# Router logits as eight more columns of the first expert's products

**Profiler page.** One profiled execution on the slowest core, in us unless ns is written; L12 is line 12 of the kernel. 1 busy time (PEld: TensorE's weight loads), 2 busy tenths in 40 slices (PEclk: granted clock), 3 DMA queues, 4 the chain that ended last, 5 costly groups with the idle time before them and its releaser, 6 DMA issues.

```text
span 318.8 us, 5476 instructions; the slowest of 8 cores (317.8 to 318.8 us)
## 1 busy us (share of the span) xinstructions
PE 312.9 (98%) x2007; PEld 280.6 (88%) x2007; DVE 229.1 (72%) x411; ACT 215.8 (68%) x373; POOL 151.1 (47%) x112
## 2 busy tenths in 40 slices
PE   8999999999999999999999999999999999999996
PEld 8888899989989989888889999998988789898995
DVE  3698578665653754958988788888998558975754
ACT  3686776676675774668978687787776657956540
POOL 1347783295298296380734461544324543363410
PEclk9999999999999999999999999999999999999999
DMA  4833326727636537141240321304200524575601
GB/s 149 223 120 96 109 89 189 214 102 199 150 120 193 155 108 205 66 151 48 69 139 4 130 69 66 111 24 132 68 0 11 171 78 141 167 217 185 212 13 66
DMA packets 11456, 37.92 MB, mean 119 GB/s; under 512 B 1547, under 2 KB 1803, under 8 KB 11430
## 3 DMA queue, kind: packets, MB, share of 16 engines
q1 hardware_dynamic: 11286, 37.32, 38.4%
q10 hardware_dynamic: 144, 0.26, 0.3%
HBM read 37.05 MB, written 0.52 MB: 118 GB/s over the span
## 4 chain that ended last, share of the span: by engine, by line
PE 93%; DVE 4%; ACT 1%; issue 1%; POOL 0%
PE PS L138 20%; PE PS L140 19%; PE PS L139 19%; PE PS L377 13%; PE PS L1360 5%; PE PS L1386 2%; PE PS L425 2%; PE PS L1387 2%; PE PS L1389 2%; PE PS L1186 2%; PE PS L1276 2%; PE PS L1221 1%; DVE XN L1049 1%; PE PS L345 1%; PE PS L1339 1%; PE PS L1195 1%
## 5 line engine op out<-in xcount | busy, mean ns | idle before, releaser
L292 POOL TENSOR_TENSOR W_lo<-RAW,W_hi 128x1024 fp32r<-128x1024 f32 x37 | 90.1, 2438 | 68.1 <-ACT W_hi L287 66.6
L287 ACT ACTIVATE W_hi<-RAW 128x1024 fp32r<-128x1024 f32 x67 | 70.6, 1056 | 13.8 <-DMA RAW<-wd 6.1
L138 PE MATMUL PS<-XTh,W_hi 128*128 128x256 f32 x200 | 57.0, 285 | 0.1
L140 PE MATMUL PS<-XTh,W_lo 128*128 128x256 f32 x200 | 56.6, 283 | 0.0
L139 PE MATMUL PS<-XTl,W_hi 128*128 128x256 f32 x200 | 56.6, 283 | 0.0
L292 DVE TENSOR_TENSOR W_lo<-RAW,W_hi 128x1024 fp32r<-128x1024 f32 x30 | 39.8, 1330 | 15.0 <-ACT W_hi L287 14.6
L138 PEld LDWEIGHTS PS<-XTh,W_hi 128*128 128x128 f32 x200 | 38.3, 191 | 1.1 <-DVE XTl L361 0.5
L139 PEld LDWEIGHTS PS<-XTl,W_hi 128*128 128x128 f32 x200 | 38.3, 192 | 0.6
L140 PEld LDWEIGHTS PS<-XTh,W_lo 128*128 128x128 f32 x200 | 38.3, 192 | 0.0
L377 PE MATMUL PS<-W_hi,CTX_OR_PROBS 128*128 128x512 f32 x124 | 33.7, 396 | 0.0
L477 POOL TENSOR_TENSOR RK<-SSK,NHALF 128x4 f32<-128x4 f32 x16 | 20.2, 1262 | 24.6 <-DVE SSK L462 24.6
(11 more groups left out here) (195 smaller groups left out, 798.4 us busy)
## 6 DMA issues: line engine op xcount, KB each, us to landing
RAW<-wb SPq DMA_DIRECT2D x24, 512.0 KB, 4.4
RAW<-wd SPq DMA_DIRECT2D x20, 512.0 KB, 4.2
RAW<-wc SPq DMA_DIRECT2D x16, 512.0 KB, 4.0
RAW<-wkv SPq DMA_DIRECT2D x7, 512.0 KB, 5.5
RAW<-wkv SPq DMA_DIRECT2D x2, 256.0 KB, 3.0
X<-x SPq DMA_DIRECT2D x2, 256.0 KB, 6.4
RAW<-ctx_t ACTq DMA_DIRECT2D x1, 256.0 KB, 4.1
RAW<-wa SPq DMA_DIRECT2D x1, 256.0 KB, 3.9
```

The source lines that it names most:

```text
L138: nc.tensor.matmul(out, a_hi, b_hi, start=first, stop=False)
L140: return nc.tensor.matmul(out, a_lo, b_hi, start=False, stop=last)
L287: nc.scalar.activation(W_hi[:, i % RING, :], RAW[:, slot, :], ACT.Copy).then_inc(w_hi, 1)
L292: ops.tensor_tensor(W_lo[:, i % RING, :], RAW[:, raw_of(i)[0], :], f32(W_hi[:, i % RING, :]), ALU.subtract).then_inc(w_lo[LO_ON_VECTOR[i]], 1)
```

**Old kernel.**

| | before |
|---|---|
| time, median of 3 (lowest, highest) | 320.8 us (320.73, 321.14) |
| span of the profiled execution, slowest core | 318.8 us |
| spans of the 8 cores | 317.8 to 318.8 us |
| TensorE matmul busy | 312.9 us (98%) |
| VectorE / ScalarE / GpSimd busy | 229.1 / 215.8 / 151.1 us |
| chain that ended last, share of TensorE | 93% |
| mean granted TensorE clock, every core | 1.000 |

**Computes.**

```python
x = x + jnp.tanh(g_ffn[1]) * _L1_ffn_ref(_layernorm(x, axis=-1), ...)

def _L1_ffn_ref(x, gate_w, w1, b1, w2, b2, shared_w1, shared_b1, shared_w2, shared_b2):
    xf = x.reshape(-1, D)                       # D = 512, 256 rows on a core
    logits = xf @ gate_w                        # gate_w: 512 x 8
    top_logits, top_idx = jax.lax.top_k(logits, 2)
    top_gates = jax.nn.softmax(top_logits, axis=-1)
    gates = jnp.sum(jax.nn.one_hot(top_idx, E, dtype=xf.dtype) * top_gates[..., None], axis=1)
    h = gelu(jnp.einsum('nd,edh->neh', xf, w1) + b1)        # 256 hidden columns each
    out_e = jnp.einsum('neh,ehd->ned', h, w2) + b2
    routed = jnp.einsum('ne,ned->nd', gates, out_e)
    shared = gelu(xf @ shared_w1 + shared_b1) @ shared_w2 + shared_b2
    return (routed + shared).reshape(B, S, D)
```

**Patch.** The router weights' high and low parts are stored behind the first expert's weights, as columns 256 to 263 of each of its four chunks. That weight tile leaves the ring's slot for a buffer of its own (FIRST_W, in the place of values that are no longer needed), with rows of 264 columns for each chunk. The first expert's products and its bias product move 264 columns, so the logits of each row tile stand in columns 256 to 263 of its bank, rows on partitions. ScalarE copies these eight columns behind each GELU. The 16 logits products, the ScalarE copy of the 16x256 logits, the two transposes and VectorE's sum of high and low go away.

```diff
-        SQ_Q = sb("SQ_Q", [P, 2, HD + 1])
+        SQ_Q = sb("SQ_Q", [P, 2, HD + 5])
...
+        FIRST_COLS = GCOLS + E
+        FIRST_W = [V012[:, 0, k].rearrange("p c n -> p (c n)")[:, 0:DC * FIRST_COLS].rearrange("p (c n) -> p c n", c=DC)
+                   for k in range(2)]
...
         def parts(tile):
+            if tile == ("w1", 0):
+                return FIRST_W[0], FIRST_W[1]
             slot = TILE_AT[tile] % RING
...
-            nc.scalar.activation(W_hi[:, i % RING, :], RAW[:, slot, :], ACT.Copy).then_inc(w_hi, 1)
+            if TILES[i] == ("w1", 0):
+                nc.scalar.activation(FIRST_W[0][:, :, 0:GCOLS], RAW[:, slot, :].rearrange("p (c n) -> p c n", c=DC),
+                                     ACT.Copy).then_inc(w_hi, 1)
+            else:
+                nc.scalar.activation(W_hi[:, i % RING, :], RAW[:, slot, :], ACT.Copy).then_inc(w_hi, 1)
...
-        GW = KT[:, 4096:4096 + DC * 2 * E].rearrange("p (c e) -> p c e", c=DC)
-        GWh, GWl = GW[:, :, 0:E], GW[:, :, E:2 * E]
+        GWh, GWl = (FIRST_W[k][:, :, GCOLS:FIRST_COLS] for k in range(2))
...
-        ROW_BIAS = SQ_Q.rearrange("p j d -> p (j d)")[:, 0:GCOLS]
+        ROW_BIAS = SQ_Q.rearrange("p j d -> p (j d)")[:, 0:GCOLS + E]
...
+                        nc.gpsimd.memset(ROW_BIAS[:, GCOLS:GCOLS + E], 0.0).then_inc(e_bias, 1)
...
                         act.wait_ge(gate_ld, 64)
-                        act.wait_ge(s_mm, T * 7)
+                        act.wait_ge(pv_mm, 4)
                         nc.scalar.activation(GWh, GATE_RAW[:, :, :], ACT.Copy).then_inc(gate_hi, 1)
...
                     nc.scalar.activation(XN[:, t, 0:GCOLS], PS[:, FIRST_BANK[t], 0:GCOLS], ACT.Gelu).then_inc(e32, 1)
-                act.wait_ge(lgt_mm, 1)
-                nc.scalar.activation(LGT, PS[0:2 * E, GT_BANK, 0:N], ACT.Copy).then_inc(lgt, 1)
+                    nc.scalar.activation(LOG[:, t, :], PS[:, FIRST_BANK[t], GCOLS:FIRST_COLS], ACT.Copy).then_inc(lg_cp, 1)
...
-                    dve.wait_ge(lg_mm, 1)
+                    dve.wait_ge(lg_cp, T)
                     dve.wait_ge(tri, 2)
-                    stacked = PS[:, LG_BANK, 0:T * 2 * E].rearrange("p (t k e) -> p t e k", t=T, k=2)
-                    step(nc.vector.tensor_reduce(LOG, stacked, AX_X, ALU.add))
...
-                        nc.tensor.matmul(PS[:, FIRST_BANK[t], 0:GCOLS], ONES, ROW_BIAS, start=True, stop=False)
+                        nc.tensor.matmul(PS[:, FIRST_BANK[t], 0:FIRST_COLS], ONES, ROW_BIAS, start=True, stop=False)
...
                     for w in (wh, wl):
-                        nc.tensor.matmul(PS[:, FIRST_BANK[t], 0:GCOLS], stationary, w[:, c * GCOLS:(c + 1) * GCOLS],
-                                         start=False, stop=False)
+                        nc.tensor.matmul(PS[:, FIRST_BANK[t], 0:FIRST_COLS], stationary, w[:, c, :], start=False, stop=False)
...
-                        last = nc.tensor.matmul(PS[:, FIRST_BANK[t], 0:GCOLS], XTl[:, c, t * P:(t + 1) * P],
-                                                wh[:, c * GCOLS:(c + 1) * GCOLS], start=False, stop=c == DC - 1)
+                        last = nc.tensor.matmul(PS[:, FIRST_BANK[t], 0:FIRST_COLS], XTl[:, c, t * P:(t + 1) * P], wh[:, c, :],
+                                                start=False, stop=c == DC - 1)
...
                     pe.wait_ge(e32, T)
+                    pe.wait_ge(lg_cp, 1)
...
-                def logits(t):
-
-                    rows = slice(t * P, (t + 1) * P)
-                    for c in range(DC):
-                        for x in (XTh, XTl):
-                            last = nc.tensor.matmul(PS[0:2 * E, GT_BANK, rows], GW[:, c, :], x[:, c, rows],
-                                                    start=c == 0 and x is XTh, stop=c == DC - 1 and x is XTl)
...
+                        if (g, n) == (1, 1):
+                            pe.wait_ge(lg_cp, T)
...
                 wait_tile(pe, ("w1", 0))
+                pe.wait_ge(gate_lo, 1)
                 for c in range(DC):
                     first_expert_hi(0, c)
                 for n in range(2):
                     ln_transpose_half(pe, n)
                 first_expert_lo(0)
-                pe.wait_ge(gate_lo, 1)
-                pe.wait_ge(c_acc, T)
-                logits(0)
                 for c in range(DC):
                     first_expert_hi(1, c)
                 first_expert_lo(1)
-                logits(1)
                 for g in range(1, EXPERT_GROUPS):
                     expert_in(g)
-                    if g == 1:
-                        pe.wait_ge(lgt, 1)
-                        for t in range(T):
-                            last = nc.tensor.transpose(PS[:, LG_BANK, t * 2 * E:(t + 1) * 2 * E], LGT[:, t * P:(t + 1) * P],
-                                                       IDENT[0:2 * E, 0:2 * E])
-                        last.then_inc(lg_mm, 1)
```

More of the change, by code:

```diff
@@ L243, in build @@
             sem("d_" + n) for n in ("gate_ld", "b2_zero", "gate_hi", "gate_lo", "b2_hi", "b2_lo", "tri"))
-        lgt_mm, lgt, lg_mm, lg, gate_exp, gate_step, gates, gt_mm, gt_hi, gt_lo = (
-            sem("d_" + n) for n in ("lgt_mm", "lgt", "lg_mm", "lg", "gate_exp", "gate_step", "gates", "gt_mm", "gt_hi", "gt_lo"))
+        lg_cp, lg, gate_exp, gate_step, gates, gt_mm, gt_hi, gt_lo = (
+            sem("d_" + n) for n in ("lg_cp", "lg", "gate_exp", "gate_step", "gates", "gt_mm", "gt_hi", "gt_lo"))
         e_bias, e_t_mm = sem("d_e_bias"), sem("d_e_t_mm")
@@ L286, in tile_hi @@
                 act.wait_ge(*tile_done(TILES[i - RING]))
-            nc.scalar.activation(W_hi[:, i % RING, :], RAW[:, slot, :], ACT.Copy).then_inc(w_hi, 1)
+            if TILES[i] == ("w1", 0):
[3 more added lines that the diff above has]
+                nc.scalar.activation(W_hi[:, i % RING, :], RAW[:, slot, :], ACT.Copy).then_inc(w_hi, 1)
         def tile_lo(eng, ops, i):
             eng.wait_ge(w_hi, i + 1)
-            ops.tensor_tensor(W_lo[:, i % RING, :], RAW[:, raw_of(i)[0], :], f32(W_hi[:, i % RING, :]),
-                              ALU.subtract).then_inc(w_lo[LO_ON_VECTOR[i]], 1)
+            if TILES[i] == ("w1", 0):
+                ops.tensor_tensor(FIRST_W[1][:, :, 0:GCOLS], RAW[:, raw_of(i)[0], :].rearrange("p (c n) -> p c n", c=DC),
+                                  f32(FIRST_W[0][:, :, 0:GCOLS]), ALU.subtract).then_inc(w_lo[LO_ON_VECTOR[i]], 1)
+            else:
+                ops.tensor_tensor(W_lo[:, i % RING, :], RAW[:, raw_of(i)[0], :], f32(W_hi[:, i % RING, :]),
+                                  ALU.subtract).then_inc(w_lo[LO_ON_VECTOR[i]], 1)
         def lo_after(eng, ops, tile):
@@ L514, in build @@
         Q_BANK, O_BANK, S_BANK, T_BANK = 2, 3, 4, 6
-        LG_BANK, GT_BANK, E1_BANK, E2_BANK = 0, 1, [2, 3], [4, 6]
+        GT_BANK, E1_BANK, E2_BANK = 1, [2, 3], [4, 6]
         def query_bank(p, t):
             return O_BANK if (p, t) == (1, 1) else Q_BANK
-        ROW_BIAS = SQ_Q.rearrange("p j d -> p (j d)")[:, 0:GCOLS]
+        ROW_BIAS = SQ_Q.rearrange("p j d -> p (j d)")[:, 0:GCOLS + E]
         ONES = SQ[:, 384:384 + P]
@@ L531, in build @@
         GS = SQ[:, 50:66].rearrange("p (t e) -> p t e", t=T)
-        LGT = SQ[0:2 * E, 128:128 + N]
         LMAX, GSUM = SQ[:, 66:68], SQ[:, 68:70]
@@ L1021, in query_sums @@
                         dve.wait_ge(vq, 1)
-                    nc.vector.tensor_reduce(VQ.rearrange("p (j t) -> p t j", j=2)[:, t, :], SQ_Q[:, :, :], AX_X,
+                    nc.vector.tensor_reduce(VQ.rearrange("p (j t) -> p t j", j=2)[:, t, :], SQ_Q[:, :, 0:HD + 1], AX_X,
                                             ALU.add).then_inc(q_sq, 1)
@@ L1446, in first_expert_bias @@
                 def first_expert_bias():
-                    pe.wait_ge(e_bias, IC + 1)
+                    pe.wait_ge(e_bias, IC + 2)
                     for t in range(T):
-                        nc.tensor.matmul(PS[:, FIRST_BANK[t], 0:GCOLS], ONES, ROW_BIAS, start=True, stop=False)
+                        nc.tensor.matmul(PS[:, FIRST_BANK[t], 0:FIRST_COLS], ONES, ROW_BIAS, start=True, stop=False)
                 def first_expert_hi(t, c):
@@ L1477, in first_expert_transpose @@
                     last.then_inc(e_t_mm, 1)
-                def logits(t):
-                    rows = slice(t * P, (t + 1) * P)
-                    for c in range(DC):
-                        for x in (XTh, XTl):
-                            last = nc.tensor.matmul(PS[0:2 * E, GT_BANK, rows], GW[:, c, :], x[:, c, rows],
-                                                    start=c == 0 and x is XTh, stop=c == DC - 1 and x is XTl)
-                    if t == T - 1:
-                        last.then_inc(lgt_mm, 1)
                 def expert_out(g):
```

**Outcome.** New time over old: 0.9968, so close to no change.

| | before | after |
|---|---|---|
| time, median of 5 (lowest, highest) | 320.75 us (320.71, 321.14) | 319.59 us (319.47, 319.81) |
| ratio, 95% interval | | 0.9968 (0.9957 to 0.9979) |
| span of the profiled execution, slowest core | 318.8 us | 317.8 us |
| TensorE matmul busy | 312.9 us, 2007 products | 312.0 us, 1989 products |
| VectorE / ScalarE / GpSimd busy | 229.1 / 215.8 / 151.1 us | 229.6 / 215.6 / 151.3 us |

The change makes the kernel faster: by the medians 1.16 us, by the ratio 1.0 us (0.7 to 1.4 us), which is 0.3%.

The account below looks back on a forecast made before the run. TensorE was taken to set the pace in the expert stage; 1.06 us (logits products) + 0.15 us (transposes) - 0.09 us (columns) = 1.1 us gained, giving 319.7 us, range 319.2 to 320.5.

Parts of the forecast that it names:

- The large term of the sum: TensorE's expert stage: removing eight logits products per row tile saves 0.53 us each, 1.06 us for both tiles.
- the two transposes: Before the second layer: they and the switches around them take 0.31 us, of which 0.15 us was counted as gained.
- the eight further columns: First expert's 24 products: 8 of 264 columns add 3% of 0.12 us each, 0.09 us.
- No one had to wait for what moved up: Tile 1's low parts, ready at 259.05, would be in time for its low products, starting near 259.4.
- a hand-over put at 0.07 us: Ahead of the second layer: about 0.07 us after VectorE's low part of the first hidden tile, ending the gap.
- The strongest way to a slower kernel: 264 columns cost much more than 3%: 0.20 us per product adds 1.9 us, giving 321.6 us; slower put at 0.08.
- The other engines: ScalarE's two eight-column copies, estimated 0.2 us each, would be hidden; the logits' path to VectorE would get shorter.
- Kept to the end: The 1.1 us gain lasts to the kernel's end, since weights are released by TensorE's own progress.

**Why the prediction was right.**

Forecast were 319.7 us and a gain of 1.1 us; measured were 319.59 us against 320.75 us, ratio 0.9968 (0.9957 to 0.9979). The large term of the sum held. Two small ones were mis-sized, and their errors partly cancelled: the two transposes were worth less than forecast, the eight further columns cost less.

**The main cause.** The gain is TensorE's issue time of the 16 logits products. With these products put back, and all else of the change kept, the kernel took 320.7 us, ratio 0.9998 (0.9989 to 1.0007) to the kernel before, and the trace showed 1.08 us more between the first expert's first product and the second layer. They had stood in the middle of the busiest engine's stream: 16 starts of 0.06 us each, and twice 0.05 us because the second product behind such a block starts after 0.17 us instead of 0.12. The forecast of 1.06 us was read from exactly these distances and held.

**No one had to wait for what moved up.** The prediction said that tile 1's low parts would be there in time. In the kernel after they ended at 259.34, and the products that read them started at 259.70; between the first expert's products and expert 1's the trace shows no gap.

**The two small transposes: a term that was mis-sized.** The prediction gave them 0.15 of the 0.31 us that they and the switches around them took, since the second layer also waits for the low part of the first hidden tile, with a hand-over put at 0.07 us. The wait was named rightly, but no row stood behind the 0.07 us, and the hand-over is 0.15 us: in the kernel after, the low part ended at 263.57 and the second layer started at 263.72, and the other cores show 0.14 to 0.15 us. So ahead of the second layer only 0.08 us came back. Put back alone, the transposes added 0.08 us to the stretch from expert 1's first product to the second layer (3.62 us against 3.54), and the second layer's second product started 0.34 us behind its first instead of 0.31. That the remaining 0.23 us is this wait was shown by issuing the four transposes of the hidden tile 0.72 us earlier: the low part then ended at 263.07, the second layer followed its predecessor after the usual 0.12 us, and that stretch fell from 3.54 to 3.30 us. The second layer's second product came 0.07 us closer as well, so the wait had cost 0.30 us. The median was 319.25 us against 319.59 us, with overlapping intervals of the ratios.

**The eight further columns.** Forecast at 0.09 us for 24 products, they cost 0.05 us: with the 16 products put back, the stretch from the first expert's first product to expert 1's took 4.52 us, against 4.47 us in the kernel before. With 384 columns instead of 264 the same products took 1.22 us more, 0.42 ns a column, and the whole kernel 321.04 us; by that slope eight columns would cost 0.08 us. The strongest way to a slower kernel, that a product wider than 256 columns would cost much more than its columns, does not occur up to 384 columns. The Trainium skill, page "TensorE: Matmul & The Clock Gate", section "Back-to-back issue gap", has N / 2.4 ns in its formula for an isolated product, 0.417 ns a column, and this case agrees with that slope.

**The other engines.** ScalarE's two copies of eight columns took 0.18 and 0.17 us, and its second GELU, at 260.38, had come after 0.27 us of idle time, so the first copy delayed nothing; the copy behind the second GELU ended at 260.83, and the transposes that read the GELU's tile started at 261.62, 0.86 us after the GELU had ended. VectorE's ranking ended at 266.72 before and at 265.31 after, 0.70 us earlier measured from expert 1's first product (5.83 and 5.13 us). That gained nothing: with the products put back, the shorter path was still there and the time was that of the kernel before.

**Kept to the end.** From the second layer's first product to VectorE's last addition 52.01 us passed before and 51.97 us after. Behind the change the trace lists no wait of TensorE for weights.

**The sum.** In the traces, 1.08 us (products) + 0.11 us (transposes, with the 0.03 us behind them) - 0.05 us (columns) = 1.14 us. From the first expert's first product to VectorE's last addition the two traces differ by 1.14 us (60.14 and 59.00 us); the forecast terms make 1.12 us. That the forecast came within 0.02 us is in part luck: the gain from the transposes (0.15 us) and the price of the columns (0.09 us) were both put 0.04 us too high.

**What to carry to other kernels.**

On an engine that is 98% busy, read the cost of small instructions as the distance between starts across their block, with the switches before and behind it, and not from their durations: here 0.53 us for eight products that are listed at 0.22 us each. Products with few stationary columns can be appended to a wider product over the same rows: here 8 columns more cost 2 ns a product (0.05 us for 24; 3.4 ns by the slope up to 384 columns) where a product of its own cost 60 ns. When an instruction is taken out, look for the second event that the next one waits for, with its hand-over time measured from the trace, as it decides how much of the gap comes back.

**What was not expected of the hardware.**

- From the end of VectorE's write to the start of the TensorE product that waits for it, 0.15 us passed (263.57 to 263.72; 0.14 to 0.15 us on the other cores), twice the 0.07 us assumed. Behind this wait the second product of 512 columns starts 0.31 us after the first, where it is 0.24 us without the wait.
- A move from products with 16 stationary columns back to products with 128 delays the second product behind it by 0.05 us (0.17 us instead of 0.12), before the change and with the products put back alike; behind the four transposes of the hidden tile the same distance is 0.20 us.
